# Macaron layer on 8 cores: rotary partner rows by DMA instead of a matmul, and three projection banks

## What was changed

The permutation matmul, its constant and its bank are dropped. The partner rows are copied within SBUF by four DMAs, each of 32 partitions of 1024 bf16, issued from ScalarE's queue after every second `silu`; signs move into the sin table. The rope of VectorE works on two pieces at once (128 x 1024), with all operands bf16 in SBUF, and its cos part is placed apart from its sin part. The freed bank becomes a third projection bank. The waits of the first projections and of the next stage's first matmuls are adapted.

```diff
-    qs = [A(f"qs{i}", 512, BF16) for i in range(2)]
-    qc = A("qc", 512, BF16)
-    qr = A("qr", 512, BF16)
+    qs = [A(f"qs{i}", 1024, BF16) for i in range(2)]
...
+    qx = A("qx", 1024, BF16)
...
-    psP = [PS(f"psP{i}", 512, F32) for i in range(2)]
-    psR = PS("psR", 512, F32)
+    psP = [PS(f"psP{i}", 512, F32) for i in (1, 2, 0)]
+    psP = psP[2:] + psP[:2]
...
         if n == 0:
-            t.wait_ge(*at("qk_sin", NG * 8 - 1))
+            t.wait_ge(*at("P_free", len(PUSE) - 3))
...
         def next_P():
             n = p["P"]
-            if n >= 2:
-                t.wait_ge(*at("P_free", n - 2))
+            if n == 1:
+                t.wait_ge(*at("x_added0", NT - 2))
+            if n >= 3:
+                t.wait_ge(*at("P_free", n - 3))
             p["P"] += 1
-            return n, psP[n % 2]
+            return n, psP[n % 3]
...
-        def rotate(n, g, u):
-            i = (g * 2 + (n == "k")) * 4 + u
-            t.wait_ge(*at("qk_silu", i))
-            if i >= 1:
-                t.wait_ge(*at("qk_sin", i - 1))
-            if i == 0:
-                t.wait_ge(*at("ld_tables"))
-            done(t.matmul(psR[:], p128t[:], qs[i % 2][:], start=True, stop=True), "rotated", i)
...
         def silu(n, g, u):
             i = (g * 2 + (n == "k")) * 4 + u
+            h = i // 2
             use = PUSE[(n, g, u)]
             s.wait_ge(*at("P", use))
-            if i >= 2:
-                s.wait_ge(*at("rotated", i - 2))
-                s.wait_ge(*at("qk_cos", i - 2))
-            done(s.activation(qs[i % 2][:], psP[use % 2][:], AF.Silu), "qk_silu", i)
+            if h >= 2:
+                s.wait_ge(*at("qk_rope", h - 2))
+            done(s.activation(qs[h % 2][:, i % 2 * 512:(i % 2 + 1) * 512], psP[use % 3][:],
+                              AF.Silu), "qk_silu", i)
             S.same(("qk_silu", i), ("P_free", use))
+            if i % 2:
+                swap(h)
+
+        def swap(h):
+            s.wait_ge(*at("qk_silu", 2 * h + 1))
+            if h >= 1:
+                s.wait_ge(*at("qk_rope", h - 1))
+            for a in (0, 64):
+                for b in (0, 32):
+                    landed(s.dma_start(out=qx[a + b:a + b + 32, :],
+                                       in_=qs[h % 2][a + 32 - b:a + 64 - b, :]), "swapped", h)
...
-        def rope(n, g, u):
...
+        def rope_cos(n, g, h):
+            i, four, over, dst = half(n, g, h)
+            v.wait_ge(*at("qk_silu", 2 * i + 1))
...
+            done(v.tensor_tensor(four(dst), four(qs[i % 2][:]), over(cosr), ALU.mult),
                  "qk_cos", i)
+
+        def rope_sin(n, g, h):
+            i, four, over, dst = half(n, g, h)
+            v.wait_ge(*at("swapped", i))
+            done(v.tensor_tensor(four(qx[:]), four(qx[:]), over(sinr), ALU.mult), "qk_sin", i)
+            v.wait_ge(*at("qk_cos", i))
             v.wait_ge(*at("qk_sin", i))
+            done(v.tensor_tensor(dst, dst, qx[:], ALU.add), "qk_rope", i)
...
                 mask(c, 0)
                 if more:
-                    rope(n, g + 1, 0)
+                    rope_cos(n, g + 1, 0)
                 mask(c, 1)
                 if more:
-                    rope(n, g + 1, 1)
+                    rope_sin(n, g + 1, 0)
                 if c + 1 < NT:
                     add_state(c)
...
                 if more:
-                    rope(n, g + 1, 2)
+                    rope_cos(n, g + 1, 1)
                     if c >= 1:
                         add_out(c - 1)
-                    rope(n, g + 1, 3)
+                    rope_sin(n, g + 1, 1)
...
-    sinr = np.tile(sin32, (4, 1)).astype(ml_dtypes.bfloat16)
+    sinr = np.tile(np.concatenate([-sin32, sin32]), (2, 1)).astype(ml_dtypes.bfloat16)
```

More of the change, by code:

```diff
@@ L161, in build_program @@
     dsin = nc.dram_tensor("d_sinr", [128, NTOK], BF16, kind="ExternalInput").ap()
-    dp128 = nc.dram_tensor("d_p128t", [128, 128], BF16, kind="ExternalInput").ap()
     dident = nc.dram_tensor("d_ident", [128, 128], BF16, kind="ExternalInput").ap()
@@ L188, in build_program @@
     ident = B("ident", 128, BF16)
-    p128t = B("p128t", 128, BF16)
+    B("spare", 128, BF16)
     mask4 = B("mask4", 512, BF16)
@@ L287, in build_program @@
     aw = {n: A("aw" + n, 8192, BF16) for n in "qkv"}
-    A("gap", GAP, F32)
+    A("gap", 64, F32)
+    qx = A("qx", 1024, BF16)
+    A("gap2", GAP - 64 - 512, F32)
     vt = [[A(f"vt{i}_{j}", DM, BF16) for j in range(2)] for i in range(2)]
@@ L389, in up_traffic @@
             if s == 70:
-                for name, dst, src in (("p128t", p128t, dp128), ("mask4", mask4, dmask),
+                for name, dst, src in (("mask4", mask4, dmask),
                                        ("cosr", cosr, dcos), ("sinr", sinr, dsin),
@@ L544, in turn_k @@
     def turn_k(y, g):
-        y.wait_ge(*at("qk_rope", (g * 2 + 1) * 4 + 3))
+        y.wait_ge(*at("qk_rope", (g * 2 + 1) * 2 + 1))
         if g >= 1:
@@ L839, in scores @@
             if b == 0:
-                t.wait_ge(*at("qk_rope", (g * 2 + 1) * 4 + 3))
+                t.wait_ge(*at("qk_rope", (g * 2 + 1) * 2 + 1))
                 if c >= 1:
@@ L904, in out_proj @@
                 S.same(("P", i), ("wo", c, hf))
[L906 to L910, removed]
         for u in (-2, -1):
             t.wait_ge(*at("turned_out0", len(TURN0) + u))
-        t.wait_ge(*at("x_added0", NT - 2))
         for n in "qk":
@@ L917, in attention_tensor @@
                 project(n, 0, u)
-                if u >= 1:
-                    rotate(n, 0, u - 1)
-            rotate(n, 0, 3)
         values(0, 0)
@@ L933, in attention_tensor @@
                     project(n, g + 1, 1)
-                    rotate(n, g + 1, 0)
                 else:
@@ L942, in attention_tensor @@
                     project(n, g + 1, 2)
-                    rotate(n, g + 1, 1)
                 elif c >= 1:
@@ L951, in attention_tensor @@
                     project(n, g + 1, 3)
-                    rotate(n, g + 1, 2)
                 if more and c >= 1:
                     out_proj(c - 1)
-                if more:
-                    rotate(n, g + 1, 3)
             if more:
@@ L1105, in normalise1 @@
             s.wait_ge(*at("state_mm", NT - 3))
-            s.wait_ge(*at("qk_rope", NG * 8 - 1))
+            s.wait_ge(*at("qk_rope", NG * 4 - 1))
         r = z["rs"][i % 2]
@@ L1208, in v_out @@
                 s.wait_ge(*at("P", use))
-                done(s.copy(vt[g % 2][j][:, hf * 512:(hf + 1) * 512], psP[use % 2][:]),
+                done(s.copy(vt[g % 2][j][:, hf * 512:(hf + 1) * 512], psP[use % 3][:]),
                      "vt_half", c, hf)
@@ L1216, in g1_out @@
             s.wait_ge(*at("P", use))
-            done(s.copy(g1[g % 2][0:64, :], psP[use % 2][0:64, 0:GTOK]), "g1_ready", g)
+            done(s.copy(g1[g % 2][0:64, :], psP[use % 3][0:64, 0:GTOK]), "g1_ready", g)
             S.same(("g1_ready", g), ("P_free", use))
@@ L1225, in tanh @@
                 s.wait_ge(*at("P", use))
-                done(s.activation(th[:, hf * 512:(hf + 1) * 512], psP[use % 2][:], AF.Tanh,
+                done(s.activation(th[:, hf * 512:(hf + 1) * 512], psP[use % 3][:], AF.Tanh,
                                   scale=0.5), "th_half", c, hf)
@@ L1545, in statistics, with half @@
             attention_statistics(v, c)
-        def rope(n, g, u):
[L1548 to L1555, removed]
+        def half(n, g, h):
+            four = lambda ap: ap.rearrange("p (m q) -> p m q", q=GTOK)
+            over = lambda ap: ap[:, g * GTOK:(g + 1) * GTOK].unsqueeze(1).broadcast_to(
+                [128, 4, GTOK])
+            dst = qkf[n][g % 2][:, 4 * h * GTOK:(4 * h + 4) * GTOK]
+            return (g * 2 + (n == "k")) * 2 + h, four, over, dst
@@ L1556, in rope @@
+        def rope_cos(n, g, h):
+            i, four, over, dst = half(n, g, h)
+            v.wait_ge(*at("qk_silu", 2 * i + 1))
             if i == 0:
                 v.wait_ge(*at("ld_tables"))
-                v.wait_ge(*at("ld_tables"))
-            done(v.tensor_tensor(two(qc[:]), two(qs[i % 2][:]), over(cosr), ALU.mult),
-                 "qk_cos", i)
-            v.wait_ge(*at("rotated", i))
-            done(v.tensor_tensor(two(qr[:]), two(psR[:]), over(sinr), ALU.mult),
-                 "qk_sin", i)
@@ L1564, in rope @@
-            v.wait_ge(*at("qk_sin", i))
[L1565 to L1569, removed]
+            if g >= 2 and h == 0 and n == "q":
+                v.wait_ge(*at("intra", 2 * g - 3, 1))
+            if g >= 2 and h == 0 and n == "k":
+                v.wait_ge(*at("scored", 2 * g - 3, 1))
@@ L1617, in add_out @@
                 xs = x[:, hf * 512:(hf + 1) * 512]
-                done(v.tensor_tensor(xs, xs, psP[use % 2][:], ALU.add), "att_half", c, hf)
+                done(v.tensor_tensor(xs, xs, psP[use % 3][:], ALU.add), "att_half", c, hf)
                 S.same(("att_half", c, hf), ("P_free", use))
@@ L1622, in attention_vector @@
         for n in "qk":
-            for u in range(4):
```

(10 more changed lines are left out.)

## What the kernel has to compute

```python
# x: [8, 2048, 1024]; ffn(y) quantises its inputs and weights in blocks of 16 and is silu(gate)*up, down
x = x + 0.5 * ffn(layernorm(x))
x = x + attention(layernorm(x))
x = x + 0.5 * ffn(layernorm(x))

def attention(x):                       # 16 heads of 64
    q, k, v = heads(x @ Wq), heads(x @ Wk), heads(x @ Wv)
    q, k = lrpe(q), lrpe(k)
    energy = (q @ k.T) * tril(ones)     # no softmax
    out = energy @ v
    out = out * sigmoid(x @ Wg1 @ Wg2)
    return (layernorm(out) * gamma + beta) @ Wo

def lrpe(x):                            # silu, then rotary position embedding
    x = silu(x)
    x1, x2 = x[..., :32], x[..., 32:]
    return concatenate([x1 * cos - x2 * sin, x1 * sin + x2 * cos], axis=-1)
```

## Where the time went without the edit

| what | us |
|---|---|
| time, median of 3 | 1494.74 (1490.73 to 1496.41) |
| span of the profiled execution, slowest core | 1493.5 (cores 1475.1 to 1493.5) |
| busy over the whole span: TensorE / VectorE / ScalarE / GpSimd | 1311.2 / 1092.1 / 689.0 / 451.3 |
| busy in 800 to 900 us: TensorE / VectorE / ScalarE | 90.35 / 74.41 / 47.39, granted clock 1.00 |
| waits of TensorE in 655 to 1045 us: for the sin product of the rotated bank | 15.3 in 13 waits |
| the same: for a projection bank, held by tanh or by the add to x | 12.8 in all |
| one group of 256 tokens, from one start of the turn of xb to the same one of the next group (824.42 to 866.44) | 42.0 |
| landing of the 512 KB loads of xr, issue to landing | 3.7 |

### Its profile

How to read it: one execution, slowest core, us unless ns; L and a number is a source line. 1 busy time by engine, 2 the same in 40 slices (tenths; PEclk the granted TensorE clock), 3 DMA queues, 4 the chain that set the end, 5 groups by cost and what they waited for, 6 DMA issues and landing times.

```text
span 1493.5 us, 24957 instructions; the slowest of 8 cores (1475.1 to 1493.5 us)
## 1 busy us (share of the span) xinstructions
PE 1311.2 (88%) x8072; PEld 707.0 (47%) x8072; DVE 1092.1 (73%) x1497; ACT 689.0 (46%) x888; POOL 451.3 (30%) x413
## 2 busy tenths in 40 slices
PE   0366788999889999997888899967999999999999
PEld 0233343544555555454555666633444444444444
DVE  6885674888786898944677766655878777777875
ACT  4684563887774454433444454434332232222322
POOL 5754552655553576711222211110000000000000
PEclk9988999999999999998999999998999999999999
DMA  7459897577945589934454653264532332232221
GB/s 205 149 176 201 179 162 193 196 241 232 277 156 191 169 267 327 304 101 124 126 164 111 177 152 111 86 197 165 163 77 55 69 87 64 67 90 64 56 72 57
DMA packets 149199, 226.25 MB, mean 151 GB/s; under 512 B 101648, under 2 KB 103952, under 8 KB 144080
## 3 DMA queue, kind: packets, MB, share of 16 engines
q1 hardware_dynamic: 148528, 216.01, 47.4%
q0 software_dynamic: 544, 8.65, 5.1%
HBM read 143.89 MB, written 73.92 MB: 146 GB/s over the span
## 4 chain that ended last, share of the span: by engine, by line
PE 62%; DVE 16%; DMA 11%; issue 6%; ACT 2%; DVEq 1%; POOL 1%; SPq 1%; ACTq 0%; POOLq 0%
PE psg L711 10%; PE psu L711 10%; PE psd L727 10%; PE psP L791 6%; DMA s_h<-hc 6%; PE psd L667 6%; PE psg L642 5%; PE psu L642 5%; PE psP L812 4%; DVE wbm L1284 2%; PE psT L614 2%; DMA hin<-s_h 2%; DMA wl<-wdown 2%; DVE wq L1303 1%; PE psP L900 1%
## 5 line engine op out<-in xcount | busy, mean ns | idle before, releaser
L1671 POOL TENSOR_TENSOR wl<-wl,wiv 128x1024 f32<-128x1024 f32 (+1 forms) x68 | 173.7, 2554 | 128.2 <-DVE wiv L1291 128.2
L642 PE MATMUL psg<-Wcg,xqT 128*128 128x512 bf16 (+1 forms) x768 | 179.9, 380 | 6.2 <-ACT Wcu L1037 3.6
L642 PE MATMUL psu<-Wcu,xqT 128*128 128x512 bf16 (+1 forms) x768 | 171.3, 367 | 0.0
L711 PE MATMUL psg<-Wg,xqT 128*128 128x512 bf16 (+1 forms) x768 | 169.0, 363 | 1.5 <-ACT xqT L1119 1.5
L711 PE MATMUL psu<-Wu,xqT 128*128 128x512 bf16 (+1 forms) x768 | 168.3, 362 | 0.0
L667 PE MATMUL psd<-Wd,hqT 128*128 128x512 bf16 x704 | 156.7, 379 | 0.0
L727 PE MATMUL psd<-Wd,hqT 128*128 128x512 bf16 x660 | 144.9, 379 | 0.1
L1143 ACT ACTIVATE sg<-psg 128x512 f32<-128x512 f32 x96 | 53.5, 559 | 182.9 <-PE psg L711 175.1
L614 PE MATMUL psT<-ident,wq 128*128 128x128 bf16 x528 | 46.6, 240 | 96.2 <-DVE wq L1303 70.4
L1707 POOL TENSOR_SCALAR rs<-mv 128x1 f32<-128x1 f32 x32 | 6.9, 214 | 396.5 <-DVE mv L1429 371.2
L642 PEld LDWEIGHTS psu<-Wcu,xqT 128*128 128x128 bf16 x768 | 76.6, 100 | 81.1 <-issue 6.8
(11 more groups left out here) (131 smaller groups left out, 2415.8 us busy)
## 6 DMA issues: line engine op xcount, KB each, us to landing
hin<-s_h SPq DMA_DIRECT2D x16, 1408.0 KB, 9.6
s_h<-hc SPq DMA_DIRECT2D x80, 256.0 KB, 5.5
xin<-x SPq DMA_DIRECT2D x32, 512.0 KB, 11.3
wl<-wgate SPq DMA_DIRECT2D x22, 512.0 KB, 4.8
wl<-wup SPq DMA_DIRECT2D x22, 512.0 KB, 4.5
wl<-wdown SPq DMA_DIRECT2D x16, 512.0 KB, 5.1
s_x<-xin SPq DMA_DIRECT2D x16, 512.0 KB, 8.4
xl<-s_x SPq DMA_DIRECT2D x16, 512.0 KB, 5.3
```

What stands on the lines that cost most here:

```text
L642: m = t.matmul(ps[n % 3][:, 0:mw], xqT0[i][:, kk * 128:(kk + 1) * 128], Wc[w][c % 3][:, kk * mw:(kk + 1) * mw], start=(kk == 0), stop=(kk ...
L711: m = t.matmul(ps[n % 3][:, 0:mw], xT[:, kk * 128:(kk + 1) * 128], z["W" + w][:, DK * m0 + kk * mw:DK * m0 + (kk + 1) * mw], start=(kk == ...
L1671: done(g.tensor_tensor(wb(x), wb(x), over16(iv, nb), ALU.mult), name + "_scaled", *key)
```

## A guess before measuring

TensorE's removed rotations and waits bounded the gain at 42 us; 12 to 20 us over 7 groups, plus up to 4 us at the stage's start, were summed to about 15 us: 1480 us, range 1464 to 1496.

## Timing with the edit

Run time went up by 2.7%.

The changed kernel takes 1534.3 us (median; the kernel before beside it 1494.55 us). The ratio of the times is 1.0271, 95% interval 1.0245 to 1.0297: 40 us slower, where 1480 us was forecast, and above the range. (One of five executions, at 1692 us, had a whole die at a clock of 0.83 and is left out of the ratio.) The profiled execution has a span of 1537.7 us, 44.2 us more than before.

The account below looks back on a forecast made before the run.

Parts of the forecast that it names:

- The upper bound and the gain on TensorE: Attention stage: 14 us of rotations, 15.3 us of sin-product waits and 12.8 us of bank waits bound the gain at 42 us.
- 0.9 and 1.7 us less 0 to 1 us: Second chunk of each group: rotations and waits saved on TensorE, less the late silu; put at 1.7 to 2.8 us.
- the 12.8 us for a bank: Attention stage: TensorE's waits for a bank, counted in the bound as time the change could remove.
- That four issues cost ScalarE 1.3 us and delay its third silu by about 1 us: Attention stage, ScalarE: issues at 0.32 us each delay the third silu, for which TensorE's fourth projection waits, about 1 us.
- That the partner rows are there 3.5 us behind the silu, so that VectorE reaches the next mask about when it did: First chunk of a group: four issues and a landing of 2 us or more; this chunk gains nothing.
- That the second chunk has slack on VectorE, so that TensorE's savings count there: Second chunk of each of 7 groups: gains 1.7 to 2.8 us, 12 to 20 us in all.
- The way to the other side that was named: Attention stage: small DMAs queue behind 512 KB transfers, 28 us lost against 15 gained, about 1507 us; slower: chance 0.09.

## Review

### Why the prediction was wrong

**The main cause.** The partner rows are brought by four DMAs after every second silu, 128 in all, issued from ScalarE's own queue. Each issue took 0.60 us there (median; 0.51 to 2.29), four in a row 2.4 to 4.1 us, and they count twice: everything behind them on ScalarE is late, and the last of the four lands late for VectorE. TensorE waits for both, and after such waits its matmuls ran at the lower clock for a while, which made 19 of the 40 us. With the copies left out altogether, the rest of the change made the kernel 1.9% faster (1460.05 us against 1487.42); with them it is 2.7% slower. With the same bytes in one copy instead of four, the kernel took 1491.71 us against 1495.77, no slower than before.

**The upper bound and the gain on TensorE: right in kind, not in place.** The forecast took 14 us of matmuls and up to 28 us of waits as the bound and about 15 us as the sum, nearly all of it in the second chunk of a group. Without the copies 27 us were gained, but most of it in the first chunk: from scores to scores (groups two to five) it took 13.9 us where the kernel before took 16.4, the second 24.4 to 24.8 us where it took 25.6. (Two slips in the sum change nothing: 0.9 and 1.7 us less 0 to 1 us are 1.6 to 2.6 us per group and not 1.7 to 2.8, and of the 12.8 us for a bank 0.4 us were a wait for the gate's input.)

**That four issues cost ScalarE 1.3 us and delay its third silu by about 1 us: mis-sized, and the step that decided.** The 0.32 us per issue came from one 512 KB load on SyncE (xr). The load of xl, of the same size and from the same queue, took 0.51 us in the same trace:

```profile
825.74 0.51 SPq L568 DMA_DIRECT2D xl<-s_x  x1
```

On ScalarE the first of four copies took 0.51 us and those behind it 0.60 us, some up to 2.29; the same copies took 0.575 us (median) on SyncE, so the engine makes little of the difference. Why some issues take longer than others no run shows. The hold-up passes on almost whole: the eight operations of yT lie between the second silu and the third, and in the run without copies ScalarE was idle there for at most 0.3 us and the fourth projection began 0.1 us behind the third silu. With the copies TensorE's fourth projection waited 2.1 to 4.0 us in both chunks of a group, 39.3 us in 15 waits (one of them 0.2 us). The third bank gave no cover, since the bank that the projection needs is the one that this silu empties. Extra copies alone, issued in the kernel before and used by nobody, cost 31 us.

**That the partner rows are there 3.5 us behind the silu, so that VectorE reaches the next mask about when it did: wrong.** VectorE used the rows 7.4 us behind the silu at the second chunk of the group from 801.64 us on and 6.6 us behind it at the first chunk of the next one; at the first four copies of each q or k projection it was 4.1 to 10.4 us. Undisturbed, the last of four copies had landed 3.8 us after the first issue, near the forecast. But the first four of a projection mostly stood beside the chunk's 512 KB load and store: those issued from 824.47 us on took 4.4 to 5.5 us each to land, the next four, with no large transfer beside them, 1.9 to 2.0 us. That the large transfers are the cause fits these times; no run tried it. Over all copies a landing took 1.9 us at least, 2.3 at the median and 8.2 at most. By the Trainium skill, "DMA: Bandwidth & Descriptors", section "Anatomy of one DMA", a DMA has a fixed cost of about 2.0 us whatever its size, fitted there for GpSimd's path; these landings of 64 KB on ScalarE's queue agree at their lower end. VectorE stood still for 75.7 us in 23 waits, 65.9 us of it at the first four copies of a projection, with all its later work of the chunk behind the sin part. Taking this wait away, with the issues in place, brought the ratio from 1.027 to 1.009.

**That the second chunk has slack on VectorE, so that TensorE's savings count there: the slack is there but in the wrong place.** VectorE still stood idle for 5.79 us before the mask at 848.25, where it had been 6.65 us before the change. The wait for the rows falls ahead of that slack: VectorE stood idle for 4.49 us before the sin part at 831.72, the add to x came late with it, and the values' projection at 840.62 waited 1.94 us for the bank that this add empties. So the second chunk, forecast to gain 1.7 to 2.8 us, took 28.1 us from scores to scores in place of 25.6, and the first chunk 18.0 in place of 16.4.

**The clock was left out, and it is about half of the loss.** With the longer gaps TensorE's granted clock in 700 to 800 us fell from 0.98 to 0.85, a mixture of 1.2 and 2.4 GHz. After an idle time of 2.44 us, 16 matmuls took 3.50 us instead of 1.92; after another of 2.53 us they kept 1.91 us, so not every gap costs it. Over seven groups the same 1104 matmuls of the q, k and output projections were busy 174.6 us instead of 155.6: 19 us more. With the extra copies put into the kernel before they were busy 171.7 us, so 16 of that run's 31 us are slow matmuls too. Without the copies they were busy 155.4 us, and the clock was 0.98 and 1.00 again. By the Trainium skill, "TensorE: Matmul & The Clock Gate", section "What's actually happening", the throttled state is the default and activity releases it; the trace agrees in so far as the slow matmuls at 812.63 stand right behind a gap.

**The sums close.** From the scores at 801.64 to those at 847.67 are 46.0 us, before the change 42.0. TensorE's waits there are 8.3 us (2.44 + 0.78 + 2.53 + 1.94 + 0.63), before 3.8; the removed rotations give back 1.8 us (8 x 0.22); the slow matmuls cost 1.6 us (3.50 less 1.92). That makes 8.3 - 3.8 - 1.8 + 1.6 = 4.3 us against 4.0 measured. This group is one of the cheaper ones: the seven lost 11.5, 3.6, 4.0, 6.9, 4.3, 5.1 and 4.9 us, the first one most, with its rows 9 to 10 us behind the first issue twice. Over all seven, TensorE's waits rose by 35.1 us (33.1 to 68.2), the slow matmuls cost 19.0 us and 56 rotations give back 12.3 us: 41.8 us against 40.2 measured.

**The way to the other side that was named** (the copies queue behind 512 KB transfers and cost VectorE 2 us more in each of 14 chunks, about 1507 us) was a real part of what happened. The first four copies of most projections did stand beside 512 KB transfers, and the last of them landed 1.4 us later at the median than that of the second four; yet a slower outcome was given a chance of 0.09 only. It missed ScalarE's hold-up, which with the landing wait taken away still kept the kernel 0.9% slower than before, and the clock.

**The two costs do not add up.** Issues on ScalarE without a landing wait cost 2.8% over no copies; landing waits with the issues on SyncE cost 2.9%; both together 4.6%. A likely reason, not shown by a run of its own, is that, where ScalarE holds TensorE up, part of VectorE's wait passes unseen, and the other way round. How much of the 1.7% left with one copy is the landing and how much the short issue was not taken apart, nor was the third bank measured by itself. No run moved the copies away from the 512 KB transfers.

### What to carry to other kernels

A DMA issued from a compute engine's queue is work of that engine: multiply the issues by what one takes for the same kind of copy, and see what stands right behind them in the queue. Fewer, larger copies save on the issue and on the last landing at once (both waits fell, from 39.3 to 6.2 us and from 75.7 to 38.2); a move to SyncE's queue took the first away (2.1 us) and left most of the second (66.0 us). Look also at what large transfers start at the same time. An in-order engine would need other work ahead of the operation that waits for the landing, here for the 4 to 10 us from the silu to the rows; no run tried that. And price a wait of TensorE at more than its length: behind it matmuls may run slow, which here cost 19 us on top of 35 us of added waits.

### What the runs showed of the hardware

- An issue of a copy within SBUF took 0.47 us by itself (128 partitions, ScalarE), 0.51 us as the first of four and 0.60 us right behind another (32 partitions, ScalarE), at most 2.29 us; on SyncE the median was 0.575 us. Two 512 KB loads took 0.32 us (xr) and 0.51 us (xl) there. In these rows the time of an issue does not go with its bytes or its partitions.
- Copies of 32 partitions landed 1.9 to 2.0 us after their own issues with no large transfer beside them, and 4.4 to 5.5 us beside a 512 KB load and a 512 KB store; the median of all 128 was 2.3 us. One copy of 128 partitions landed 3.1 us after its issue (median), but the single one was complete earlier, since three issues before it fell away.
- After an idle time of 2.44 us 16 of TensorE's matmuls took 3.50 us, after one of 2.53 us 1.91 us; in all, the slower matmuls behind such waits cost 19 us in seven groups.
- The issues count as idle time of the engine in the busy shares: ScalarE's share went from 46% to 45%, while its queue held 128 issues of 0.6 us.
